# A masked residual taken by a predicated copy, an earlier branch word, and later products on GpSimd

## The edit

VectorE makes a predicate `reach` (t < length) once. The diagonal tap of each filter is raised by D + 1 in place of D, so that the convolution gives x + y, and a predicated copy takes that over x from PSUM where `reach` is set; y and GpSimd's adds go. The word that picks the long or narrow stage is made on its own by a small product and read by VectorE and TensorE ahead of the table. TensorE's build of the first filters and its part of the routing move behind its branch. GpSimd makes its products for the last 48 heads after the low part of head 0, and the steps that use them move down by one or two heads.

```diff
-        SINES_AT = {3: 0, 4: 1, 5: 2}
-        FILTERS_AT = {8: 1, 9: 2, 10: 3}
+        SINES_AT = {4: 0, 5: 1, 6: 2}
+        FILTERS_AT = {9: 1, 10: 2, 11: 3}
...
             for hs in (FIRST, OTHERS):
+                if hs == OTHERS:
+
+                    pool.wait_ge(u_low, 1 + FREE)
...
-            def residual(it, s):
-                pool.wait_ge(y_done, it * UNROLL + s + 1 + FREE)
-                nc.gpsimd.tensor_tensor(x_in[s][:, :], x_in[s][:, :], y[s % BUFS][:, :], ALU.add).then_inc(x1_done, 1)
...
-            decay(OTHERS, 4)
...
+                    if h == 2:
+                        decay(OTHERS, 4)
...
+            V.tensor_scalar(reach[:, :], step_row[:, :], len_f[:, 0:1], None, ALU.is_lt).then_inc(reach_ready, 1)
+            V.tensor_scalar(scal[:, 5:6], len_f[:, :], float(NARROW), None, ALU.is_gt).then_inc(lengths_ready, 1)
...
             def sine_phase(part):
+                if part:
+
+                    dve.wait_ge(phases, 2)
...
+            dve.wait_ge(long_counted, 1)
+            V.tensor_scalar(is_long[0:1, :], cols_ps[0:1, 2:3], 1.0, None, ALU.min).then_inc(long_ready, 1)
             for step in STEPS_OF_FACTORS:
                 step(0)
+            dve.wait_ge(long_ready, 1)
+            long_ = dve.value_load(is_long[0:1, 0:1], min_val=0, max_val=1)
...
+            link(V.tensor_scalar(d_col[0:RA, :], d_col[0:RA, :], ident[0:RA, RA - 1:RA], None, ALU.add))
             add_skip(0)
...
-            def mask(it, s, width):
+            def take(it, s, width):
...
-                dve.wait_ge(x1_done, h - BUFS + 1 + FREE)
-                V.scalar_tensor_tensor(y[s % BUFS][:, 0:width], step_row[:, 0:width], len_f[:, 0:1],
-                                       prod_ps[:, s % BUFS, 0:width], ALU.is_lt, ALU.mult).then_inc(y_done, 1)
+                V.nop(nofuse=True)
+                V.copy_predicated(x_in[s][:, 0:width], reach[:, 0:width], prod_ps[:, s % BUFS, 0:width]
+                                  ).then_inc(x1_done, 1)
...
-                dve.wait_ge(y_done, H + FREE)
-                dve.wait_ge(x1_done, H - 1 + FREE)
-                V.tensor_tensor(x_in[UNROLL - 1][:, :], x_in[UNROLL - 1][:, :], y[(H - 1) % BUFS][:, :], ALU.add
-                                ).then_inc(x1_done, 1)
...
-            FACTORS_AT = (0, 1, 2, 4, 5, 6, 7)
-            dve.wait_ge(table_ready, 1)
-            long_ = dve.value_load(table[0:1, LONG_AT:LONG_AT + 1], min_val=0, max_val=1)
+            FACTORS_AT = (2, 3, 4, 5, 6, 7, 8)
...
+            pe.wait_ge(lengths_ready, 1)
+            T.matmul(cols_ps[0:1, 2:3], scal[:, 5:6], ones[:, 0:1], start=True, stop=True).then_inc(long_counted, 1)
+            pe.wait_ge(long_ready, 1)
+            long_ = pe.value_load(is_long[0:1, 0:1], min_val=0, max_val=1)
...
             def filter_stage(width):
+                pe.wait_ge(e1_ready, 1)
+                make_filters(0)
+                pe.wait_ge(k_copied, 1)
+                turn_head(0, 0, 0, 0)
...
+                pe.wait_ge(table_ready, 1)
...
-            pe.wait_ge(table_ready, 1)
-            long_ = pe.value_load(table[0:1, LONG_AT:LONG_AT + 1], min_val=0, max_val=1)
             with pe.If(long_):
                 filter_stage(L)
```

More of the change, by code:

```diff
@@ L44 @@
 STEP_AT = 2 * SLOTS
-LONG_AT = STEP_AT + TILES
+TABLE = STEP_AT + TILES
 MAKE = NA
@@ L89, in cond_resid_kernel @@
         len_f = place("len_f", [1], F32)
-        table = place("table", [LONG_AT + 1], I32)
+        table = place("table", [TABLE], I32)
+        is_long = place("is_long", [1], I32)
         assert top[0] <= nc.sbuf_usable_end
@@ L96, in cond_resid_kernel @@
         x_in = [place(f"x_in{i}", [L], F32) for i in range(UNROLL)]
-        step_row = at("step_row", [L], F32, plain_at)
+        reach = at("reach", [L], I32, plain_at)
         assert top[0] <= plain_at
         top[0] = wt1_at + 4 * WHALF
-        y = [place(f"y{i}", [L], F32) for i in range(BUFS)]
         strip = [place(f"strip{i}", [L], F32) for i in range(BUFS)]
@@ L122, in cond_resid_kernel @@
         picked = place("picked", [SLOTS], F32)
-        rows = place("rows", [LONG_AT + 1], F32)
+        rows = place("rows", [TABLE], F32)
         d_col = place("d_col", [H], F32)
+        step_row = place("step_row", [L], F32)
         zeros = place("zeros", [PAD], F32)
@@ L142, in cond_resid_kernel @@
         route_ps = prod_ps[:, 0, HALF:HALF + 2 * NA]
-        cols_ps = prod_ps[:, 0, HALF + 2 * NA:HALF + 2 * NA + 2]
-        tiles_ps = prod_ps[:, 0, HALF + 2 * NA + 2:HALF + 2 * NA + 2 + TILES]
-        rows_ps = prod_ps[:, 1, 0:2 * SLOTS + 1]
+        cols_ps = prod_ps[:, 0, HALF + 2 * NA:HALF + 2 * NA + 3]
+        tiles_ps = prod_ps[:, 0, HALF + 2 * NA + 3:HALF + 2 * NA + 3 + TILES]
+        rows_ps = prod_ps[:, 1, 0:2 * SLOTS]
         def sem(name):
@@ L177, in cond_resid_kernel @@
         table_ready = sem("table_ready")
+        lengths_ready = sem("lengths_ready")
+        long_counted = sem("long_counted")
+        long_ready = sem("long_ready")
         x_loaded = [sem(f"x_loaded{i}") for i in range(UNROLL)]
@@ L188, in cond_resid_kernel @@
         conv_done = sem("conv_done")
-        y_done = sem("y_done")
+        reach_ready = sem("reach_ready")
         x1_done = sem("x1_done")
@@ L341, in _ @@
             link(nc.gpsimd.memset(d_col[:, :], 0.0))
-            for i in range(BUFS):
-                link(nc.gpsimd.memset(y[i][:, NARROW:L], 0.0))
             link(nc.gpsimd.iota(scal_i[:, 2:3], pattern=[[0, 1]], base=0, channel_multiplier=1))
@@ L358, in _ @@
                 sb = steps_b[:, :].unsqueeze(1).to_broadcast([P, n, RB])
-                nc.gpsimd.tensor_tensor(big[5][:, hs, :], rate, sa, ALU.mult).then_inc(decays, 1)
-                nc.gpsimd.tensor_tensor(big[6][:, hs, :], rate, sb, ALU.mult).then_inc(decays, 1)
                 if hs == OTHERS:
@@ L364, in _ @@
                     nc.gpsimd.tensor_tensor(big[4][:, hs, :], turns, sb, ALU.mult).then_inc(phases, 1)
-            pool.sem_inc(x1_done, FREE)
-            def residual(it, s):
-                pool.wait_ge(y_done, it * UNROLL + s + 1 + FREE)
-                nc.gpsimd.tensor_tensor(x_in[s][:, :], x_in[s][:, :], y[s % BUFS][:, :], ALU.add).then_inc(x1_done, 1)
[L372 to L377, removed]
+                nc.gpsimd.tensor_tensor(big[5][:, hs, :], rate, sa, ALU.mult).then_inc(decays, 1)
+                nc.gpsimd.tensor_tensor(big[6][:, hs, :], rate, sb, ALU.mult).then_inc(decays, 1)
             def tile_rest(t, s):
@@ L553, in _ @@
         def _(dve):
-            for free in (strip_used, y_done, u_low):
+            for free in (strip_used, x1_done, u_low):
                 dve.sem_inc(free, FREE)
@@ L650, in _ @@
             link(V.tensor_copy(scal[:, 1:2], scal_i[:, 1:2]))
-            go(V.tensor_scalar(scal[:, 5:6], len_f[:, :], float(NARROW), None, ALU.is_gt))
+            V.tensor_scalar(reach[:, :], step_row[:, :], len_f[:, 0:1], None, ALU.is_lt).then_inc(reach_ready, 1)
+            V.tensor_scalar(scal[:, 5:6], len_f[:, :], float(NARROW), None, ALU.is_gt).then_inc(lengths_ready, 1)
             V.tensor_scalar(member[:, :], iota_f[:, 0:NA], scal[:, 1:2], None, ALU.is_equal).then_inc(member_ready, 1)
@@ L772, in _ @@
             link(V.tensor_scalar(left, iota_f[0:1, 0:TILES], -1.0, rt[0:1, 5, 0:1], ALU.mult, ALU.add))
-            go(V.tensor_scalar(rows[0:1, LONG_AT:LONG_AT + 1], rows_ps[0:1, 2 * SLOTS:2 * SLOTS + 1], 1.0, None, ALU.min))
             link(V.tensor_scalar(left, left, 0.0, 5.0, ALU.max, ALU.min))
-            link(V.scalar_tensor_tensor(rows[0:1, STEP_AT:LONG_AT], left, float(ON), tiles_ps[0:1, :], ALU.mult, ALU.add))
+            link(V.scalar_tensor_tensor(rows[0:1, STEP_AT:TABLE], left, float(ON), tiles_ps[0:1, :], ALU.mult, ALU.add))
             V.tensor_copy(table[0:1, :], rows[0:1, :]).then_inc(table_ready, 1)
@@ L833, in heads_of @@
                             low_parts(it, s)
-                            mask(it if s else it - 1, (s - 1) % UNROLL, width)
+                            take(it if s else it - 1, (s - 1) % UNROLL, width)
                         if s < len(between):
@@ L841, in filter_stage @@
                     meanwhile[h + 2] = lambda i=i: add_skip(i)
-                dve.wait_ge(phases, 2)
                 first_its = GH // UNROLL
@@ L858, in filter_stage @@
                     heads_of(it)
-                mask(H // UNROLL - 1, UNROLL - 1, width)
-                dve.wait_ge(y_done, H + FREE)
-                dve.wait_ge(x1_done, H - 1 + FREE)
-                V.tensor_tensor(x_in[UNROLL - 1][:, :], x_in[UNROLL - 1][:, :], y[(H - 1) % BUFS][:, :], ALU.add
-                                ).then_inc(x1_done, 1)
+                take(H // UNROLL - 1, UNROLL - 1, width)
             low_parts(0, 0)
+            dve.wait_ge(reach_ready, 1)
             LATE = 10
-            FACTORS_AT = (0, 1, 2, 4, 5, 6, 7)
-            dve.wait_ge(table_ready, 1)
```

(35 more changed lines are left out.)

## The computation

```python
K = 2.0 * einsum('hn,hnl->hl', Ct, exp(dtA[:, :, None] * arange(L))).real   # a filter per head
y = irfft(rfft(x, 2 * L) * rfft(K, 2 * L))[..., :L]                         # causal convolution
y = y + x * D[:, None]
x = x + y * (arange(L)[None, :] < length[:, None])[:, None, :]
x = x + einsum('bsi,boi->bso', x, weight[adapter_ids])                      # weight: 16 x 1024 x 1024
```

## Baseline

| what | value |
|---|---|
| median of 3 runs | 1317.49 us (1313.81 to 1319.96) |
| the profiled execution's own time | 1320.12 us |
| its span in the profile | 1318.4 us |
| busy: PE, DVE, POOL, ACT | 1202.9, 853.3, 407.3, 284.0 us |
| products of the last stage, L1078 (PE) | 3312, 756.2 us busy |
| products of the convolution, L1014 (PE) | 2304, 381.3 us busy |
| mask, L796 (DVE), mean of one | 1162 ns |
| add of y to x, L370 (POOL), mean of one | 3337 ns |
| store of a head, issue to landing (median) | 4.0 us |
| load of a head, issue to landing (median) | 4.1 us |
| last mask, L796 (chain of waits) | 530.56 us, for 1.18 us |
| add of the last head, L863 (chain of waits) | 531.76 us, for 1.23 us |
| first product of the last stage (chain of waits) | 543.36 us |
| products that build filters, L961 (PE), from 60 to 531 us | 96, 3.6 us busy |

### Its profile

The page is one execution under the profiler, slowest core; times in us unless marked ns, Lnnn a source line. Parts: engine busy times, 40 slices in busy tenths (PEclk is TensorE's granted clock), DMA queues, the critical chain, the costliest instruction groups (busy, mean ns, idle before and its releaser), DMA issues.

```text
span 1318.4 us, 23111 instructions
## 1 busy us (share of the span) xinstructions
PE 1202.9 (91%) x6284; PEld 1055.6 (80%) x6285; DVE 853.3 (65%) x675; ACT 284.0 (22%) x288; POOL 407.3 (31%) x168
## 2 busy tenths in 40 slices
PE   0499989998898999699999999999999999999996
PEld 0388989888888999588888888888887887888885
DVE  7788568884478554597755666561639929927940
ACT  1342323222222232111111111111111111111110
POOL 5144534444444454232222222222221321222220
PEclk9999989999999999799999999999999999999998
DMA  6146677678887665798775777674657857766421
GB/s 162 65 156 213 207 231 225 206 230 235 236 247 218 234 239 191 183 260 198 196 191 125 193 194 195 159 184 119 166 144 177 208 132 174 186 157 151 128 73 43
DMA packets 154808, 238.35 MB, mean 181 GB/s; under 512 B 14098, under 2 KB 112530, under 8 KB 154770
## 3 DMA queue, kind: packets, MB, share of 16 engines
q1 hardware_dynamic: 90866, 134.60, 39.4%
q10 hardware_dynamic: 63904, 103.31, 26.2%
HBM read 170.46 MB, written 70.03 MB: 182 GB/s over the span
## 4 chain that ended last, share of the span: by engine, by line
PE 56%; issue 25%; POOL 13%; DVE 3%; DMA 1%; DVEq 0%; ACTq 0%; POOLq 0%; ACT 0%; SPq 0%
PE prod_ps L1078 54%; POOL x_in L370 12%; PE prod_ps L1014 2%; DVE wt L825 1%; DVE wt L821 1%; DVE turned L816 1%; POOL big L360 0%; DMA x_dram<-x_in 0%; DMA x_in<-in_x_dram 0%; PE turned_ps L970 0%; POOL big L359 0%; DVE raw L814 0%; POOL big L364 0%; POOL big L363 0%; DMA xn<-x_dram 0%
## 5 line engine op out<-in xcount | busy, mean ns | idle before, releaser
L1078 PE MATMUL prod_ps<-wt,u_split 128*128 x3312 | 756.2, 391 | 19.1 <-ACT u_split L495 12.8
L1078 PEld LDWEIGHTS prod_ps<-wt,u_split 128*128 128x128 f32 x3312 | 625.0, 189 | 150.0 <-issue 20.1
L1014 PE MATMUL prod_ps<-t_split,u_split 128*128 128x400 f32 (+7 forms) x2304 | 381.3, 323 | 9.9 <-DVE u_split L788 9.9
L1014 PEld LDWEIGHTS prod_ps<-t_split,u_split 128*128 128x128 f32 x2304 | 367.5, 192 | 21.7 <-DVE u_split L788 12.0
L384 POOL TENSOR_TENSOR u_split<-plain,u_split 128x1024 fp32r<-128x1024 f32 x69 | 175.6, 2545 | 584.5 <-ACT u_split L495 584.5
L370 POOL TENSOR_TENSOR x_in<-x_in,y 128x1024 f32<-128x1024 f32 x63 | 210.2, 3337 | 281.7 <-DVE y L796 281.7
L889 DVE STREAM_TRANSPOSE plain<-xn 128x1024 f32<-128x1024 f32 x69 | 85.0, 1232 | 194.1 <-POOL u_split L384 187.8
L502 ACT COPY res<-prod_ps 128x1024 f32<-128x1024 f32 x69 | 70.0, 1015 | 607.2 <-PE prod_ps L1078 607.2
L825 DVE TENSOR_TENSOR wt<-turned,wt 128x2048 f32 (+1 forms) x64 | 165.2, 2581 | 9.0 <-DVE wt L821 9.0
L796 DVE SCALAR_TENSOR_TENSOR y<-step_row,len_f,prod_ps 128x912 f32<-128x912 f32 x64 | 74.4, 1162 | 130.2 <-PE prod_ps L1014 130.0
L816 DVE STREAM_TRANSPOSE turned<-raw 128x2048 f32<-128x2048 f32 x64 | 148.0, 2312 | 2.2
(11 more groups left out here) (158 smaller groups left out, 123.5 us busy)
## 6 DMA issues: line engine op xcount, KB each, us to landing
raw<-in_L_cond_weight_dram SPq DMA_DIRECT2D x256, 256.0 KB, 5.3
xn<-x_dram ACTq DMA_DIRECT2D x138, 256.0 KB, 3.6
out_dram<-res ACTq DMA_DIRECT2D x138, 256.0 KB
x_in<-in_x_dram SPq DMA_DIRECT2D x64, 512.0 KB, 4.1
strip<-kpad_dram SPq DMA_DIRECT2D x64, 512.0 KB, 4.8
x_dram<-x_in ACTq DMA_DIRECT2D x64, 512.0 KB, 4.0
kpad_dram<-kmat SPq DMA_DIRECT2D x4, 64.0 KB, 3.6
c_sb<-in_L_cond_C_dram SPq DMA_DIRECT2D x1, 32.0 KB, 2.2
```

Source lines behind the costliest of these rows:

```text
L1014: ins = T.matmul(acc[:, lo:hi], u[:, lhs, m, :], t[:, rhs, lo - P * m:hi - P * m], start=(m == 0 and (lhs, rhs) == (0, 0)), stop=last, ski ...
L1078: ins = T.matmul(prod_ps[:, s, HALF * half:HALF * half + HALF], u_split[s][:, lhs, c, :], wt[:, bass.ds(at_buf + at_w, HALF)], start=(c == ...
```

## A guess before measuring

The prediction took TensorE to bound the convolution stage. It summed 1317.5 - 30 - 9 - 3 - 1.2 + 3, near 1277 us, and 4 us more for VectorE's relief gave 1273 us, range 1256 to 1291 us.

## Timing with the edit

New time over old: 0.9653, so faster.

| | before | after |
|---|---|---|
| median of 4 runs | 1318.72 us (1313.81 to 1327.41) | 1276.12 us (1271.42 to 1278.02) |
| the profiled execution: own time, span | 1320.12, 1318.4 us | 1277.81, 1276.1 us |
| first product of the convolution begins | 59.90 us | 46.19 us |
| last mask or copy begins, behind the last product of the convolution | 530.56 us | 491.02 us |
| first product of the last stage begins | 543.36 us | 502.59 us |

The ratio is 0.9653, with a 95% interval of 0.9609 to 0.9696: 42.6 us faster by the medians, against 44.5 forecast. In the profiled executions the 42.3 us lie as follows: the first product comes 13.7 us earlier, the convolution stage (from the first product to the last mask or copy) is 25.9 us shorter (470.7 to 444.8), the last head's add is gone (1.2), and the rest (1.5) is a difference behind the stage, which the change does not touch.

The account below looks back on a forecast made before the run.

Parts of the forecast that it names:

- The round trip has no slack: Convolution stage before: a buffer of x goes round in about 12.8 us plus issue, against 13.1 us for two heads.
- Both losses: Convolution stage: TensorE's 24.1 us idle for x and 9.9 for low parts come from GpSimd's add; 30 us return.
- 3 us of slack: Convolution stage: without the add, a buffer's round keeps 3 us spare, even if the predicated copy costs 1 us more.
- The add slows VectorE, and that ends: Convolution stage: GpSimd's add slows VectorE's SBUF subtractions; taking it out ends that.
- 4 us more in the heads with factors: Heads with filter factors: further relief of VectorE saves 4 us, taking the forecast from near 1277 to 1273 us.
- 9 us from VectorE's chain: Ahead of the convolution stage: VectorE's chain from 25 to 37 us shrinks by about 9 us without GpSimd's late products.
- 3 us from the branch: Ahead of the second transposes: the early branch word spares TensorE issue time, about 3 us behind the last low part.
- 3 us against it: Convolution stage: filters are ready one head later, so strip 15 comes later and 3 us are lost.
- The other side: Convolution stage: predicated copy over 4 us makes VectorE exceed 6.53 us a head; about 1325 us; 0.03 within 0.5%, 0.02 slower.

## Afterwards

### Why the prediction was right, and which terms were off

The main cause of the gain is that a buffer of x goes round faster. GpSimd's add stood between a head's convolution and its store, and the next load of that buffer waits for the store; from the end of the mask to the issue of the store 3.8 us passed, and with the predicated copy 0.4 us (medians). Holding each store back for three idle iotas on GpSimd, 3.7 us from copy to store, with everything else of the change kept, gave 1324.4 us beside 1275.7 for the change itself: the whole gain gone, while VectorE's subtraction of the strip stayed at 1.219 us. The predicated copy alone, in the kernel before, gave 1286.5 us beside 1324.3.

- **The round trip has no slack** (12.8 us of steps against two heads of 6.53): right. In the kernel with held stores the chain of waits ran round the loop of store and load, 21.15 us where three undisturbed heads take 19.6. That kernel's stage, 489.3 us, was longer than the 470.7 us before, so it shows that such a hold suffices, and not the add's share to the microsecond.
- **Both losses, the idle time for x and for the low parts, come from GpSimd's add; 30 us return.** The mechanism held. The predicated copy alone shortened the stage by 31.3 us; in the full change it was 25.9. The idle time for low parts went from 9.9 to 0.6 us, and TensorE's busy time in the stage fell by 8.3 us. That matmuls are slower behind a gap shows at head 15 of the kernel before (timeline, 140 to 190 us):

```profile
171.30 1.97 PE L970 MATMUL turned_ps<-ident,x_in 128*128 128x128 f32 x8 [4.92 <-DMA x_in<-in_x_dram]
```

  The granted clock of TensorE was 0.50 there, the lower of its two levels (1.2 GHz, not 2.4), and the eight transposes took 1.97 us, not 1.09. The mis-sized part is x: 16.2 of 24.1 us of idle time stayed. One wait of 7.1 us of it, at head 15, is told below; the other 9.1 us lie in six waits. One of these, 2.2 us at head 4, follows a store that stood behind GpSimd's late products, which the forecast left out. The step that failed is that 3 us of slack would be left in every round. It took the median store and load, 4.0 and 4.1 us; in this profile these are 4.8 and 4.4, and single ones are longer. The chain of waits after the change shows one such round (start, duration, what):

```profile
275.26 7.26 DMA x_dram<-x_in
...
282.53 5.86 DMA x_in<-in_x_dram
...
288.44 1.09 PE turned_ps L966 x8
```

  Store and load take 13.1 us together there, while pieces of a weight matrix are loaded as well. How often this happens differs: a second profile of the changed kernel (own time 1271.4 us) has medians of 4.0 and 4.3 us, 10.6 us of idle time for x (6.9 of it at head 15), and a stage of 436.5 us, 34.2 less than before. So the 5 us by which the first profile's stage misses the forecast are less than the 8.3 us between two executions of one kernel.
- **The add slows VectorE, and that ends; 4 us more in the heads with factors.** Right, and under-sized: heads 2 to 10 went from 64.2 to 56.6 us. With GpSimd adding idle buffers beside, they took 64.1 again; by the medians that contention costs about 14 us (1290.6 against 1276). It is a second cause. How the two share the gain is not fully shown, as the held stores lost everything without it. By heads, 22.0 of the stage's 25.9 us lie in heads 15 to 63, where the adds beside cost nothing in the profiled execution (320.9 us; 324.9 and 319.1 without them), and 7.6 us in heads 2 to 10; heads 10 to 15 took 3.5 us longer.
- **The front, 9 us from VectorE's chain and 3 us from the branch:** 13.7 us measured. With GpSimd's late products made early again the first product began at 56.3 us instead of 46.2; the other 3.5 us are the early branch word's. The sum counted this as time at the end in any case. In full that holds only with the short round: with the mask and the adds put back, the first product was 13.9 us earlier than before, and of that 8.3 us were left at the end by the medians (1315.9 beside 1324.3), in the profiled executions 3.4 us at the end of the stage.
- **3 us against it, from filters one head later:** about right. With the predicated copy, and with GpSimd's products made early, heads 2 to 15 took 93.8 us with the old filter steps and 97.2 with the new ones, one profile of each. The chain of waits after the change shows where they go (start, duration, what):

```profile
140.21 1.23 DVE x_in L796
...
141.90 0.49 SPq L231
...
145.32 8.37 DMA x_in<-in_x_dram
...
153.73 1.97 PE turned_ps L966 x8
```

  The store of the last filter waits for VectorE's last step, four weight loads follow, and the load of x for head 15 is issued behind them and takes 8.4 us: 7.1 us of TensorE's idle time, where it was 4.9 us.
- **The other side, a predicated copy of over 4 us that holds back every product, at about 1325 us,** did not come: the copy takes 1.231 us where the mask took 1.162.

The total came near (1273 forecast, 1276.1 measured). In the profiled executions the shortfall in x (25.9 us of stage, where 30, 4 and -3 made 31) was met in part by the front (13.7 for 12) and by 1.5 us behind the stage that no step foresaw. To that extent the closeness is luck.

### What to carry to other kernels

Where a buffer is loaded again only after its own result is stored, add up the steps from the last read of one round to the first use of the next, and compare with the heads that pass meanwhile: an engine with much idle time can set the pace by standing in that loop. A term of the sum that starts a stage earlier counts in full at the end only if the stage is not held by such a loop. Use the slow stores and loads of crowded stretches for the slack, not the median.

### What the runs showed of the hardware

In these runs GpSimd slowed VectorE by what both read, not by being busy. In the kernel before, the subtraction of two SBUF operands that meets a running add takes 3.42 us instead of 1.22 (timeline of the kernel before, 280 to 300 us):

```profile
279.96 3.32 POOL L370 TENSOR_TENSOR x_in<-x_in,y 128x1024 f32<-128x1024 f32 x1 [5.21 <-DVE y L796]
...
280.93 3.42 DVE L784 TENSOR_TENSOR t_split<-strip,t_split 128x1024 fp32r<-128x1024 f32 x1
```

It ends 1.1 us behind the add's end, about its own length. The subtraction with one operand in PSUM averaged 1.22 us in every kernel, and iotas, which read nothing, slowed neither. The Trainium skill, in "SBUF — State Buffer", section "Who interferes with whom", says that a VectorE instruction with two SBUF inputs contends with a GpSimd one that reads SBUF and not with one that only writes it, and that the order of issue decides who blocks; these rows agree, as the subtraction, issued 0.97 us after the add, is the one that waits, and beside iotas it took 1.219 us.
